# A circular shift made by the layout of the input instead of by copies in the kernel

### What does this kernel compute?

```python
# x: (128, 128, 56, 56)
def conv(x, W):                                  # x already normalized over channels
    t = x.reshape(n, 2, 64, 56, 56).sum(axis=1)  # fold the two channel halves
    t = t.reshape(n, 32, 2, 56, 56)
    w1 = stack of 3 neighbouring groups (padded)
    w1 = jnp.roll(w1, 1, axis=5)                 # circular shift along the width
    wp = jnp.pad(w1, ... (1, 1))                 # one zero at each end of a row
    w2 = jnp.stack([wp[..., l:l + 56] for l in range(3)], axis=5)
    out = jnp.einsum('nijmplo,jimlk->njpok', w2, W)
    return jnp.roll(..., 1, axis=1)              # circular shift along the height
x = x + conv(_ln_c(x), conv_W)                   # _ln_c: (x - mean) / std over channels
t = tokens(x)
t = t + ffn(_ln_t(t), ...)   # linear, batch norm over all tokens, a recurrence with sigmoid
```

### Which lines change?

The host lays out a second copy of the input, moved one row and one column round. The folded halves are loaded from it; the whole images still come from the unmoved one. The padded rows of the convolution's input become 57 elements long, one zero and 56 values, with the zero of the next row closing the row before. The copy of the last row, the copy of the last column and the semaphores of both go, the spread of 1/std becomes one product instead of two, and the third tap is as wide as the others. The normalization waits for its own step's fold, no longer for that of the whole pair.

```diff
-PADW = W + 2
+ROWP = W + 1
+XHW = ROWS * ROWP + 2
...
+        def padded(t, a):
+            return xhl[:, t.n % XHSLOTS, a, 0:ROWS * ROWP].rearrange("p (r w) -> p r w", w=ROWP)[:, :, 1:ROWP]
...
-                at_least(sp, s_xn, (p - PLSLOTS) * TPI + min(last + 1, TPI))
+                at_least(sp, s_xn, (p - PLSLOTS) * TPI + last)
...
-                                 pair_tokens(p)[i, 0:HALF, first * TN:last * TN]).then_inc(s_low[k][p % PLSLOTS], 16)
+                                 pair_tokens(rb, p)[i, 0:HALF, first * TN:last * TN]).then_inc(s_low[k][p % PLSLOTS], 16)
...
-                    act.wait_ge(s_xl, t.n + 1)
-                    v = xhl[:, t.n % XHSLOTS]
-                    act.copy(v[:, :, :, 1:2], v[:, :, :, PADW - 1:PADW]).then_inc(s_wrap, 1)
...
-                    act.copy(xhl[:, t.n % XHSLOTS, 0, :, 2:PADW], normed(t)).then_inc(s_xh, 1)
+                    act.copy(padded(t, 0), normed(t)).then_inc(s_xh, 1)
...
-                    act.wait_ge(s_fold, t.n + 1)
-                    low = folded[:, t.pair % PLSLOTS]
-                    act.copy(low[:, 0:1, :], low[:, H:H + 1, :]).then_inc(s_wrapped_row, 1)
...
-            dve.memset(xhl[:, :, :, :, 0:1], 0.0).then_inc(s_fixed, 1)
+            dve.memset(xhl[:, :, :, :], 0.0).then_inc(s_fixed, 1)
...
-                dve.wait_ge(s_fold, (t.pair + 1) * TPI)
-                dve.wait_ge(s_wrapped_row, t.pair + 1)
-                dve.tensor_tensor(normed(t), folded[:, t.pair % PLSLOTS, ROWS * t.g:ROWS * (t.g + 1), :],
-                                  normed(t), ALU.mult).then_inc(s_xn, 1)
+                dve.wait_ge(s_fold, t.n + 1)
+                dve.tensor_tensor(rbank[:, 0:TN], folded[:, t.pair % PLSLOTS, TN * t.g:TN * (t.g + 1)],
+                                  rbank[:, 0:TN], ALU.mult).then_inc(s_xn, 1)
...
-                pe.matmul(rbank[:, 0:W], pick_pair[:, (t.g - 1) % TPI, :], rows[:, TN - W:TN], start=True, stop=True)
-                pe.matmul(rbank[:, W:TN], pick_pair[:, t.g, :], rows[:, 0:TN - W], start=True, stop=True).then_inc(s_rb, 1)
+                pe.matmul(rbank[:, 0:TN], pick_pair[:, t.g, :], rstd[(t.pair + 1) % 2][:, :],
+                          start=True, stop=True).then_inc(s_rb, 1)
...
-                    width = W - 1 if tap == 2 else W
...
-                    dst = cbank[:, i, 0:TN].rearrange("p (r w) -> p r w", w=W)[:, :, 0:width]
-                    return pe.matmul(dst, w[half, tap, :], xhl[half, t.n % XHSLOTS, a, :, tap:tap + width], start=first, stop=last)
-
-                pe.wait_ge(s_wrap, t.n + 1)
+                    rows = xhl[half, t.n % XHSLOTS, a, tap:tap + ROWS * ROWP].rearrange("p (r w) -> p r w", w=ROWP)[:, :, 0:W]
+                    return pe.matmul(cbank[:, i, 0:TN], w[half, tap, :], rows, start=first, stop=last)
+
+                pe.wait_ge(s_xl, t.n + 1)
...
+    rolled = [np.ascontiguousarray(np.roll(b, (1, 1), (2, 3))) for b in blocks]
```

More of the change, by code:

```diff
@@ L42 @@
 LAG_NORM = 13
-LAG_WRAP = 14
 LAG_CONV = 14
@@ L122, in norm_round, with metaformer_layer @@
     return (n if 0 < n <= ROUNDS else None), at
-def metaformer_layer(nc, xb, conv_w, ffn_w, ffn_v, gamma, beta, out):
+def metaformer_layer(nc, xb, rb, conv_w, ffn_w, ffn_v, gamma, beta, out):
     x1_dram = nc.dram_tensor("x1_dram", (OWN, C, TOK), F32).ap()
@@ L132, in metaformer_layer, with pair_tokens @@
     out_tok = out.rearrange("b c h w -> c b (h w)")
-    def pair_tokens(pair):
+    def pair_tokens(blocks, pair):
         first = 2 * (pair % OWN_PAIRS)
-        return xb[pair // OWN_PAIRS][first:first + 2].rearrange("b c h w -> b c (h w)")
+        return blocks[pair // OWN_PAIRS][first:first + 2].rearrange("b c h w -> b c (h w)")
     with ExitStack() as ctx:
@@ L159, in metaformer_layer @@
         FOLDED = taken[0]
-        folded = carve(PLSLOTS * (H + 1) * W).rearrange("p (s r w) -> p s r w", s=PLSLOTS, w=W)
+        folded = carve(PLSLOTS * TOK).rearrange("p (s t) -> p s t", s=PLSLOTS)
         UPPER = taken[0]
@@ L175, in metaformer_layer @@
         cw = carve(TAPS * 128).rearrange("p (l k) -> p l k", l=TAPS)
-        xhl = carve(XHSLOTS * 2 * ROWS * PADW // 2).bitcast(F16).rearrange("p (k a r w) -> p k a r w", k=XHSLOTS, a=2, w=PADW)
-        XS1 = 4 * TN + (PLSLOTS * (H + 1) + PUSLOTS * H) * W + 2 * TOK
+        xhl = carve(XHSLOTS * 2 * XHW // 2).bitcast(F16).rearrange("p (k a n) -> p k a n", k=XHSLOTS, a=2)
+        XS1 = 4 * TN + (PLSLOTS + PUSLOTS) * TOK + 2 * TOK
         taken[0] = 0
@@ L270, in metaformer_layer @@
         s_fold = sem("folded_and_squares_joined")
-        s_wrapped_row = sem("last_row_in_front")
         s_sum0 = sem("step_summed")
@@ L280, in metaformer_layer @@
         s_xn = sem("normed_ready")
-        s_wrap = sem("wrapped_ready")
         s_xh = sem("normed_high_ready")
@@ L335, in normed @@
             return rbank[:, 0:TN].rearrange("p (r w) -> p r w", w=W)
+        def padded(t, a):
+            return xhl[:, t.n % XHSLOTS, a, 0:ROWS * ROWP].rearrange("p (r w) -> p r w", w=ROWP)[:, :, 1:ROWP]
         def low_at(t):
-            return FOLDED + (t.pair % PLSLOTS * (H + 1) + ROWS * t.g + 1) * W
+            return FOLDED + t.pair % PLSLOTS * TOK + TN * t.g
         def up_at(t):
@@ L360, in load_lower @@
             def load_lower(p, first, last):
-                at_least(sp, s_xn, (p - PLSLOTS) * TPI + min(last + 1, TPI))
+                at_least(sp, s_xn, (p - PLSLOTS) * TPI + last)
                 k = first // XPART
                 for i in range(2):
-                    dst = folded[HALF * i:HALF * (i + 1), p % PLSLOTS, 1:H + 1, :].rearrange("p r w -> p (r w)")
+                    dst = folded[HALF * i:HALF * (i + 1), p % PLSLOTS, :]
                     sp.dma_start(dst[:, first * TN:last * TN],
-                                 pair_tokens(p)[i, 0:HALF, first * TN:last * TN]).then_inc(s_low[k][p % PLSLOTS], 16)
+                                 pair_tokens(rb, p)[i, 0:HALF, first * TN:last * TN]).then_inc(s_low[k][p % PLSLOTS], 16)
             def load_upper(p):
@@ L373, in load_upper @@
                     sp.dma_start(upper[HALF * i:HALF * (i + 1), p % PUSLOTS, :],
-                                 pair_tokens(p)[i, HALF:C]).then_inc(s_up[p % PUSLOTS], 16)
+                                 pair_tokens(rb, p)[i, HALF:C]).then_inc(s_up[p % PUSLOTS], 16)
             def load_images(p, first, last):
@@ L379, in load_images @@
                 sp.dma_start(xs[:, p % XSLOTS, :, first * TN:last * TN],
-                             pair_tokens(p)[:, :, first * TN:last * TN].rearrange("b c t -> c b t")
+                             pair_tokens(xb, p)[:, :, first * TN:last * TN].rearrange("b c t -> c b t")
                              ).then_inc(s_x[first // XPART][p % XSLOTS], 16)
@@ L402, in _ @@
                         rows = slice(HALF * i, HALF * (i + 1))
-                        sp.dma_start(folded[rows, p, 1:H + 1, :].rearrange("p r w -> p (r w)")[:, a:b],
-                                     pair_tokens(p)[i, 0:HALF, a:b]).then_inc(s_first[p][k], 16)
-                        sp.dma_start(upper[rows, p, a:b], pair_tokens(p)[i, HALF:C, a:b]).then_inc(s_first[p][k], 16)
+                        sp.dma_start(folded[rows, p, a:b], pair_tokens(rb, p)[i, 0:HALF, a:b]).then_inc(s_first[p][k], 16)
+                        sp.dma_start(upper[rows, p, a:b], pair_tokens(rb, p)[i, HALF:C, a:b]).then_inc(s_first[p][k], 16)
             sp.dma_start(w_nat[:, :], ffn_w).then_inc(s_param, 16)
@@ L422, in _ @@
                 if p >= PIECED:
-                    events.append((TPI * (p - PLSLOTS) + XPART + 1 + LAG_NORM, load_lower, (p, 0, XPART)))
+                    events.append((TPI * (p - PLSLOTS) + XPART + LAG_NORM, load_lower, (p, 0, XPART)))
                     events.append((TPI * (p - PLSLOTS + 1) + LAG_NORM, load_lower, (p, XPART, TPI)))
@@ L574, in tick @@
                     act.activation(msq[0:32, n % 3], sums[32:64, 0:TN], ACT.Square).then_inc(s_msq, 1)
-                t = Step(j, LAG_WRAP)
-                if t.live:
-                    act.wait_ge(s_xl, t.n + 1)
-                    v = xhl[:, t.n % XHSLOTS]
-                    act.copy(v[:, :, :, 1:2], v[:, :, :, PADW - 1:PADW]).then_inc(s_wrap, 1)
                 t = Step(j, LAG_SQ1)
@@ L609, in tick @@
                     act.activation(sq[:, t.n % 2], two_steps(low_at(t), up_at(t)), ACT.Square).then_inc(s_sq, 1)
-                t = Step(j, LAG_SUMS)
-                if t.live and t.g == TPI - 1:
-                    act.wait_ge(s_fold, t.n + 1)
-                    low = folded[:, t.pair % PLSLOTS]
-                    act.copy(low[:, 0:1, :], low[:, H:H + 1, :]).then_inc(s_wrapped_row, 1)
                 if n is not None and at == 3:
@@ L748, in normalize @@
                 dve.wait_ge(s_rb, t.n + 1)
-                dve.wait_ge(s_fold, (t.pair + 1) * TPI)
-                dve.wait_ge(s_wrapped_row, t.pair + 1)
```

(22 more changed lines are left out.)

### Where does the old version spend its time?

The page is one execution under the profiler, slowest core; times in us unless marked ns, Lnnn a source line. Parts: engine busy times, 40 slices in busy tenths (PEclk is TensorE's granted clock), DMA queues, the critical chain, the costliest instruction groups (busy, mean ns, idle before and its releaser), DMA issues. The chain is left out here.

```text
span 2638.1 us, 50547 instructions; the slowest of 8 cores (2631.4 to 2638.1 us)
## 1 busy us (share of the span) xinstructions
PE 2478.7 (94%) x18284; PEld 1036.0 (39%) x18284; DVE 2344.3 (89%) x3486; ACT 1921.0 (73%) x3408; POOL 2130.5 (81%) x1217
## 2 busy tenths in 40 slices
PE   4999999999999999999999999999999999799996
PEld 1333333333333333333333333333333333266664
DVE  4577779999999999999999999999999999889995
ACT  3666667777777777777777777777777776477774
POOL 5577769999999999999999999999999996644444
PEclk8999999999999999999999999999999999999998
DMA  8988887777777777777777777777777762445522
GB/s 200 267 232 221 222 244 203 192 192 191 190 192 189 191 190 189 191 196 196 196 196 196 195 196 190 192 186 189 192 192 191 192 185 99 154 140 197 196 100 99
DMA packets 82093, 498.61 MB, mean 189 GB/s; under 512 B 9848, under 2 KB 18092, under 8 KB 67756
## 3 DMA queue, kind: packets, MB, share of 16 engines
q1 hardware_dynamic: 81844, 495.31, 69.8%
HBM read 437.27 MB, written 51.69 MB: 185 GB/s over the span
## 5 line engine op out<-in xcount | busy, mean ns | idle before, releaser
L354 POOL TENSOR_TENSOR arena<-arena 128x896 f32<-128x896 f32 x440 | 919.9, 2091 | 265.7 <-ACT arena L609 265.6
L536 POOL TENSOR_TENSOR arena<-arena 128x896 f16<-128x896 f32 x448 | 856.1, 1911 | 28.0 <-ACT arena L627 23.1
L946 PE MATMUL banks<-arena,cw_all 64*128 64x448 f16 x7056 | 744.6, 353 | 37.7 <-DVE arena L765 32.5
L586 ACT ACTIVATE arena<-arena 128x896 f32<-128x896 f32 x448 | 426.0, 951 | 393.6 <-DVE arena L765 393.6
L765 DVE TENSOR_TENSOR arena<-arena,banks 128x896 f32<-128x896 f32 x448 | 480.3, 1072 | 60.2 <-PE banks L946 44.3
L961 PE MATMUL banks<-arena,wc_h 128*128 128x448 f16 x1792 | 487.5, 354 | 37.7 <-POOL arena L536 33.6
L782 DVE BATCH_NORM_STATS2 arena<-banks 128x6 f32<-128x448 f32 x896 | 515.2, 615 | 4.1 <-PE banks L961 4.1
L946 PEld LDWEIGHTS banks<-arena,cw_all 64*128 64x128 f16 x7056 | 320.9, 94 | 441.9 <-issue 139.6
L773 DVE TENSOR_TENSOR arena<-arena,banks 128x896 f32<-128x896 f32 x448 | 482.8, 1078 | 2.5 <-PE banks L933 0.5
L978 PE MATMUL banks<-arena,sel_pair 128*32 128x448 f32 x896 | 426.8, 559 | 34.5 <-DVE arena L354 18.3
L609 ACT ACTIVATE arena<-arena 128x896 f32<-128x896 f32 x448 | 425.4, 950 | 28.6 <-DMA arena<-x 20.9
(11 more groups left out here) (127 smaller groups left out, 2811.9 us busy)
## 6 DMA issues: line engine op xcount, KB each, us to landing
arena<-x SPq DMA_DIRECT2D x64, 1792.0 KB, 10.3
arena<-x SPq DMA_DIRECT2D x124, 784.0 KB, 18.3
arena<-x SPq DMA_DIRECT2D x64, 1344.0 KB, 15.2
arena<-x SPq DMA_DIRECT2D x132, 448.0 KB, 12.7
arena<-x SPq DMA_DIRECT2D x124, 336.0 KB, 15.2
x_dram<-arena SPq DMA_DIRECT2D x8, 3136.0 KB, 21.1
arena<-x_dram SPq DMA_DIRECT2D x4, 6272.0 KB, 23.5
out_x<-arena SPq DMA_DIRECT2D x4, 6272.0 KB, 20.1
```

Of the source, the lines that this page charges most:

```text
L354: eng.tensor_tensor(low, low, two_steps(k + TN, up_at(t)), ALU.add).then_inc(s_fold, 1)
L536: pool.tensor_tensor(ul[:, t.n % 3], xs[:, t.pair % XSLOTS, :, TN * t.g:TN * (t.g + 1)], uh[:, t.n % 3], ALU.subtract).then_inc(s_ul, 1)
L586: act.activation(x1sq[:, t.n % 2], xs[:, t.pair % XSLOTS, :, TN * t.g:TN * (t.g + 1)], ACT.Square).then_inc(s_sq1, 1)
L946: return pe.matmul(dst, w[half, tap, :], xhl[half, t.n % XHSLOTS, a, :, tap:tap + width], start=first, stop=last)
```

### How long did it take before?

| | |
|---|---|
| time, median of 3 | 2639.99 us (2639.59 to 2641.34) |
| profiled execution, span of the slowest core | 2638.1 us |
| spans of the 8 cores | 2631.4 to 2638.1 us |
| granted TensorE clock, either die | 0.989 |
| PE busy | 2478.7 us (94%) |
| DVE busy | 2344.3 us (89%) |
| POOL busy | 2130.5 us (81%) |
| ACT busy | 1921.0 us (73%) |
| HBM traffic | 437.27 MB read, 51.69 MB written, 185 GB/s |

### What did the forecast say?

It took a loop through PE, ACT, DVE and POOL to set the first stage's period per pair. Terms of 3 us and perhaps 2 us, products cancelling, were summed as 2640 less 4: 2636 us, range 2620 to 2646.

### What happened to the run time?

Change in run time: -0.21%.

The changed kernel takes 2634.36 us, the kernel before 2639.62 us on the same chip (medians of 17 runs each); the ratio is 0.9979, with a 95% interval of 0.9971 to 0.9987. It is faster by about 5.3 us. Some executions of either kernel had a die at a lower granted clock; the comparisons leave them out.

What follows compares the result with a forecast made beforehand.

Steps and rivals of the forecast that it cites:

- the step on which the gain rests: First stage: the wrap copy and PE's wait for it stand beside the loop; removing them gives 0.05 us a pair.
- its account of the first pairs: First eight pairs, with more work on ACT: the change may give 2 us.
- its 0.05 us a pair: First stage: of about 96 us of ACT copies, 0.05 us a pair counts, 64 times: 3 us.
- Its terms of 3 and 2 us: First stage: 3 us from 64 pairs at 0.05 us; 2 us from the first eight pairs.
- the products at nothing: PE's products: the single spread saves perhaps 0.02 us a step; the wider third tap takes it back.
- a loop that sets the period of a pair: First stage, 448 steps in groups of seven: a loop through PE, DVE, ACT and POOL; PE waits 0.48 us for POOL.
- 47.9 us of weight-load idleness: PE's 106 waits for the wrap, first stage: without them PE only arrives earlier at its wait for POOL.
- the single spread (0.02 us a step): PE: the single spread product streams the same 448 columns and saves perhaps 0.02 us a step.
- the wider tap (three times 5 ns): PE's convolution: the third tap widens from 440 to 448 columns, costing 5 ns three times a step.
- A shift of all engines by 0.3 us a pair: Rival, first stage: the earlier convolution shifts all engines, 0.3 us a pair, near 2620 us; no chance of its own given.
- Rows of odd length: Rival: each convolution product or DVE's low part dearer, 0.03 us a step on the loop, near 2650 us; slower: 0.15.

### Why the prediction came out as it did

The forecast was 2636 us, a gain of 4 us, with 2620 to 2646 us as the range; the kernel took 2634.36 us against 2639.62 us, a gain of 5.3 us. Size and direction held, but the step on which the gain rests was false, and so was its account of the first pairs. That the sum came near is in good part luck: its 0.05 us a pair was set on a copy that it held to be off the path, without a way by which the time would arrive. Its terms of 3 and 2 us, with the products at nothing, also add up to 5 us, where the sum takes 4.

**Main cause.** The gain comes from removing ACT's copy of the last column; the rest of the change, taken together, costs a little. With that copy and PE's wait for it alone taken out of the kernel before, its time came to 0.9975 of what it was (0.9965 to 0.9985), and the period of a pair of images, in the long stretch where it is steady, fell from 33.663 to 33.564 us. With a copy of the same size put back in the same place of ACT's order, the changed kernel's gain was gone: 1.0007 of the time of the kernel before (0.9997 to 1.0017), period 33.709 us instead of 33.598.

**The step that failed.** The prediction saw a loop that sets the period of a pair: PE waits for POOL, ACT and DVE make the statistics from PE's sums, DVE then adds to the images, ACT squares them, and the squares release POOL. It said that the wrap copy (ACT's copy of the last column) stands beside this loop, since there is none between ACT's wait for DVE's addition and POOL's start. It looked at the second of ACT's two passages in that loop. In the tick before, the copy stands between ACT's statistics squares and its image squares, and pushes the image squares back by 0.11 us (from the start of the last statistics square to the first image square it is 1225.86 - 1225.31 = 0.55 us before, and 1220.89 - 1220.45 = 0.44 us after). They release POOL's addition, and POOL's addition holds a DVE operation with which no semaphore connects it: DVE's last statistics operation (64x448 f32, variance plus epsilon) ended 247 ns after POOL's addition in every pair, with a spread of 2 ns, and so its length was 0.50 or 0.72 us in turn; in the changed kernel it is 0.43 us, its least, or 0.60 us. In the mean it is 0.609 us before and 0.512 us with the copy alone left out, and the 0.097 us between them is all but the whole of the 0.099 us by which the period fell. DVE's addition to the images comes behind it, and the loop goes on from there. The profile shows no wait here, only a longer instruction; a reading by waits and releasers alone misses the link. When that DVE operation was replaced in both kernels by a form that POOL doesn't hold, the kernel with the copy was no longer the slower one: 33.664 us a pair for the kernel before, 33.690 us for the changed one.

The Trainium skill, SBUF — State Buffer, section "Who interferes with whom", says that a tensor_scalar can enter a mode in which DVE uses a pair of ports that it shares with GpSimd (POOL), if its operands meet the mode's conditions, that whichever of the two issues first has the pair for its whole instruction while the other is blocked, and that the form which also writes out its accumulator doesn't take the pair. The trace agrees: the DVE operation's end is tied to POOL's (247 ns), POOL's next operation is lengthened from 1.89 to 2.04 us in turn, and neither happens in the form with the sum.

**PE's wait for the wrap.** The prediction counted it as 47.9 us of weight-load idleness that is worth next to nothing, because PE only arrives earlier at its wait for POOL. That held in the steady stretch: the copy put back cost the same with PE waiting for it (33.709 us a pair) and without (33.708 us). It missed the start. There ACT waited for the first loads with the copy behind them in its order, and PE stood 4.2 us before one convolution (on the slowest core of the kernel before). The second pair's period was 32.7 us on all cores of the kernels in which PE waits for such a copy, and 32.1 us on all cores of the changed kernel, and on seven of eight when the copy was put back without PE's wait.

**The sizes.** 0.05 us a pair, 3 us in all, was forecast for the steady stretch; the whole change measured 0.065 us a pair, 3.4 us from the tenth pair to the 64th. But this is a sum of unlike terms. The wrap copy's removal gives 0.099 us. The products take back 0.015 us. Between the kernel before without the wrap copy (33.564) and the changed kernel with PE's products as before (33.584) another 0.019 us is lost to what remains: the row length of 57, the loads from the moved copy and their order, the wait for the fold, the row copy. Which of these it is was not tried and stays open.

**The first eight pairs.** 2 us were forecast for the first eight pairs, those of the core's own images among them, because ACT has more to do there. The reason was wrong: PE sets the pace there (it was busy 198.5 us of the 200 us from 200 to 400 us), and taking out the wrap copy left the period at 42.33 us. The change made these pairs dearer, 42.38 us, and with the old products they went back to 42.34 us. What was gained early was gained in the first two pairs, 0.6 us of it in the second by the end of PE's wait; that the size came near is luck.

**The products.** The prediction had the single spread (0.02 us a step) pay for the wider tap (three times 5 ns). In the traces the spread occupies 0.204 us of PE's time in two products and 0.200 us in one, from its start to that of the next product (medians over 374 and 375 steps). So it saves 4 ns a step and not 20, and the balance is 0.045 us a pair on the wrong side where PE sets the pace.

**The ways that it did not take.** A shift of all engines by 0.3 us a pair (2620 us) didn't come, as PE waits 0.48 us for POOL in the changed kernel just as before. Rows of odd length didn't make products or DVE's low part dearer by 0.03 us a step (2650 us): the low part takes 617 ns in both, and all that the change cost besides is 0.034 us a pair, the 0.015 and 0.019 us above.

How the gain adds up, from the medians of the cores in the two profiled executions: 3.4 us in the steady stretch and 0.6 us in the second pair, less 0.2 us in the third to the tenth, is 3.8 us. After the 64th pair nothing clear was gained (426.1 and 425.9 us). The first pair gave 2.6 us more in these two executions, but there the cores of one execution differ by up to 6 us, and the timed difference of 5.3 us leaves about 1.5 us for it. What makes up that part stays open.

### What carries over to other kernels?

Before work that was taken off a lightly used engine is called free, follow what stands behind it in that engine's order, and what that releases, through both passages of a loop. An instruction whose length varies from pair to pair while its end keeps a fixed distance from another engine's end may well be waiting for it, though no wait is shown; comparing the two ends over many repetitions finds such a link, and putting the instruction into another form tests it. Where several engines are within a few per cent of each other, the period of the repeated unit, read from the traces on every core, tells apart changes of 0.02 us a period that the time of the whole kernel can't.

### What did the runs show of the hardware?

- A DVE tensor_scalar of 64x448 f32 from SBUF to SBUF, begun while POOL's 128x896 f32 addition ran, ended 247 ns after it (spread 2 ns in 49 pairs, on all eight cores of the kernel before); in the changed kernel, where POOL's end was early enough, it took 0.43 us. The form that also writes a sum took 593 to 595 ns whatever POOL did.
- The effect goes both ways: POOL's next operation took 2.04 us behind the held DVE operation, and 1.89 us elsewhere and with the sum form.
- An ACT copy of 128x16 f16 has a length of 0.25 us in the timeline, but delayed the next instruction by only 0.11 us: in the timeline each starts before the one ahead of it ends.
